# Token-ordered rows gathered by the experts, and a written-out opening of both attentions

## The chip, the cores and the metric

The kernel runs on one core of a Trainium2 chip. The metric is the device time of one execution in microseconds (us), lower is better. The engines are PE (TensorE, matrix products), DVE (VectorE), ACT (ScalarE), POOL (GpSimd) and SP (SyncE, which here only issues DMAs). They run their own instruction lists side by side and meet at semaphores.

## What is computed

Four sentences of 1024 tokens with 256 features go through two layers. Layer 0 is a cross attention over 64 context rows (16 heads of 64) and a quantised gated MLP. Layer 1 is a cross attention over the same context (60 and 4 keys, two softmaxes) and a mixture of experts. Only the forms that the change touches are shown:

```python
x = x + _L0_xattn_ref(_layernorm(x), ctx, ...)
x = x + _L0_ffn_ref(_layernorm(x), ...)
x = x + _L1_xattn_ref(_layernorm(x), ctx, ...)
x = x + _L1_ffn_ref(_layernorm(x), Wr, br, W1, b1, W2, b2)
# _L1_ffn_ref: 8 experts, each token goes to its best 2
scores = einsum('bsd,de->bse', x, Wr) + br
_, topk_idx = top_k(scores, 2)
weights = softmax(where(chosen, scores, -inf))
out += (relu(xi @ W1[i] + b1[i]) @ W2[i] + b2[i]) * weights[..., i:i+1]   # i = 0..7
```

## The kernel before

Tokens are worked on in 32 tiles of 128 (NT = 32). Each engine's order of work is written out by hand in a function per stage; a stage ends with a barrier of all engines.

**Attention** (`attention`, from line 467; used twice). For tile t the steps are: `norm` (ACT, line 633), `turn_x` (PE transposes, 573), `high_x` (ACT, 639) and `rest_x` (DVE, 717) which split it in two float16 halves, `scores` (PE, 585), `take_scores` (ACT copy out of PSUM, 644), `maxima` (DVE, 712), `subtract` (POOL, 927), `exps` (ACT, 654), `sums` and `inverses` (DVE, 730 and 735), `normalise` (POOL, 927), `turn_probs` (PE, 596), `high_p`/`rest_p` (650 and 723), `output` (PE, 607), `residual` (DVE, 740), `add_bias` (POOL, 940). All engines run `step(k)` for k from -4 on; in step k the tiles k+4 (norm), k+3 (scores), k+2 (exps), k (turning of probabilities) and k-1 (output) are in work. For k < 0 (`opening(k)`) `turn_x`, `high_x` and `rest_x` come first in the step. So ACT's order at the start is norm 0, high 0, norm 1, high 1, take_scores 0, norm 2, high 2, take_scores 1, exps 0, norm 3 and so on: the norm of tile 2 stands behind the copy of the scores of tile 0. In layer 0 DVE also does a piece of the MLP's weight quantisation in each step (`levels(k)`, lines 794 to 828) for k from -2 to 29.

**Routing** (`route`, from line 1686). Tiles are taken in 8 chunks of 4. ACT normalises a tile into the payload `pay` (line 1860), PE turns it and makes the scores, DVE picks the best two (`choose`), and `place` computes softmax weights and then, from a count inside the chunk (`rank`, two matmuls) and a running total, the position of each row in a list per expert. POOL then issues, for each tile and each of its two experts, one indirect DMA (line 1803) that scatters 128 rows of 1040 bytes from `pay` into `xs` in device memory: 64 in all. A payload buffer is used again when its scatters have landed. Besides, the 16 halves of the experts' second weights are loaded by SP (1756), scaled by ACT (`high`, 1870) and DVE (`low`, 1946); a half's buffer is one of four. At the end SP writes pad rows behind each expert's list (line 1772, 16 DMAs), and DVE makes a table of tiles.

**Experts** (`experts`, from line 2072). 32 tiles of 256 rows of one expert and 4 tiles that mix two spans of 128 (the last has one): 36 tiles and 71 spans. Step k of PE: `turn_x(k+2)`, `up(k+1)`, `down(k)`. Step k of DVE: `rest_x(k+2)`, `weigh(k-1)` (2275, 2283), `keep_meta(k)` (2243 to 2249), `take_meta(k+1)` (2235), `split_h(k+1)` (2263, 2265). SP loads the rows of tile k+3 with one direct DMA (2141) into the row buffer that tile k+1 used, once that tile is turned and its meta is taken. POOL's `add(i)` issues one indirect DMA per 128 rows (2308) which adds weighted rows into the output in device memory; each waits until the one before it has landed (`need(pool, added, 16 * (Q * i + q))`). `keep_meta(i)` rewrites the index buffer of tile i-2 and so waits until that tile's adds have landed (`need(dve, added, 16 * Q * (i - 1))`).

Of the kernel before, what the change touches and what calls it, by code (L numbers as in the profile page):

```python
# [50 lines left out]
CAP = T + TR  # L51
# [4 lines left out]
NTL = ND + NM  # L56
EPS = 1e-5
# [399 lines left out]
def in_steps_by(eng, n, lead, lag, u, step):  # L457

    for k in range(-lead, u):
        step(k, k % u)  # L460
    with eng.Fori(1, n // u - 1, 1) as i:
        for j in range(u):
            step(u * i + j, j)
    for k in range(n - u, n + lag):
        step(k, k % u)


def attention(nc, tag, groups, bias_in, x_res, mv, rstd, nmr, stats, ident, M, VW, unscale, experts_w=None, ssq=None, w1=None, totals=None,
# [7 lines left out]
    with Scope(nc, tag) as s:  # L476
# [16 lines left out]
        ve, sd = (x[:, :, :, :].rearrange("p j h g -> p (j h g)")[:, 0:SOON] for x in (mx, sm))  # L493
        mv_r, ve_r, sd_r, rs_r = (s.sem(n) for n in ("mv_r", "ve_r", "sd_r", "rs_r"))
# [65 lines left out]
        def _(pe):  # L560
# [50 lines left out]
            def step(k, j):  # L611
                if opening(k):
                    turn_x(k + 4, j % 2)
# [4 lines left out]
                if there(k + 4, NT) and not opening(k):  # L618
                    turn_x(k + 4, j % 2)
# [7 lines left out]
            in_steps_by(nc.tensor, NT, 4, 1, NS, step)  # L627

        @block.scalar
        def _(act):  # L630
# [72 lines left out]
            in_steps_by(nc.scalar, NT, 4, 0, NS, step)  # L703
# [4 lines left out]
        def _(dve):  # L708
# [153 lines left out]
            def step(k, j):  # L862
                if opening(k):
                    rest_x(k + 4, j % 2)
# [12 lines left out]
                if quant and -2 <= k < 30:  # L877
                    levels(k)
# [6 lines left out]
                if there(k + 4, NT) and not opening(k):  # L885
                    rest_x(k + 4, j % 2)
# [25 lines left out]
            for k in range(-4, NT + 2):  # L912
# [10 lines left out]
        def _(pool):  # L923
# [29 lines left out]
            in_steps_by(nc.gpsimd, NT, 4, 0, NS, step)  # L953
# [732 lines left out]
def route(nc, w, router, b1T, eid, x_res, mv, rstd, nmr, ident, w2, ssq, sums, unscale, xs, acc, table):  # L1686
# [3 lines left out]
    NB = 4  # L1690
    NK = NT // TK
    NS = 4
    HIGHS = ((),) + 5 * ((1, 3),) + 2 * ((0, 1, 3),)
    with Scope(nc, "rt") as s:
# [56 lines left out]
        def _(sp):  # L1751
# [11 lines left out]
            for q in range(NS, 2 * E):  # L1763
                load_half(q)
            sp.wait_ge(cst, CONSTS)
            for q in range(TR // P):
                sp.dma_start(xs[E * CAP + q * P:E * CAP + (q + 1) * P, :], pad[:, :]).then_inc(padded, 16)
            sp.wait_ge(cnt_r, 1)
            for e in range(E):
                n = nc.sync.value_load(cnt[0:1, e:e + 1], min_val=0, max_val=T)  # L1770
                for q in range(TR // P):
                    sp.dma_start(xs[bass.ds(n + (e * CAP + q * P), P), :], pad[:, :]).then_inc(padded, 16)
            sp.wait_ge(padded, 16 * (E + 1) * (TR // P))
# [3 lines left out]
        def _(pool):  # L1777
# [3 lines left out]
            g.iota(base[:, :], pattern=[[CAP, E]], base=0, channel_multiplier=0,  # L1781
# [5 lines left out]
            g.memset(whole[:, E:E + 1], 0.0).then_inc(cst, 1)  # L1787
# [5 lines left out]
            pool.wait_ge(cst, 10)  # L1793
            g.affine_select(out=tri[:, :], in_=tri[:, :], compare_op=ALU.is_gt, fill=0.0, base=0,
                            pattern=[[1, P]], channel_multiplier=-1).then_inc(cst, 1)
            g.memset(run[:, :], 0.0).then_inc(cst, 1)

            last_row = g.to_reg(E * CAP - 1)
            for t in range(NT):
                c, i = divmod(t, TK)  # L1800
                pool.wait_ge(meta_r, c + 1)
                for k in range(2):
                    g.indirect_dma_start(out=xs[:, :], out_offset=bass.IndirectOffsetOnAxis(ap=pos[c % NB][:, i, k:k + 1], axis=0),
                                         in_=pay[c % NB][:, i, :], in_offset=None, bounds_check=last_row,
                                         oob_is_err=True).then_inc(sent[t % (NB * TK)], 16)
            for j in range(NB * TK):
                pool.wait_ge(sent[j], 32 * len(range(j, NT, NB * TK)))

        @block.tensor
        def _(pe):  # L1810
# [29 lines left out]
            for t in range(NT):  # L1840
# [7 lines left out]
                if t % TK == 2 and t > TK:  # L1848
                    rank(t // TK - 1)
# [577 lines left out]
```

## Time and profile before

| | |
|---|---|
| median of 3 runs | 1417.27 us (1416.7 to 1419.04) |
| the profiled execution | 1416.92 us, its span 1415.2 us |
| mean granted clock of TensorE | 0.909 |
| PE busy | 1213.5 us (86%) |
| DVE, ACT, POOL busy | 1025.3, 801.6, 522.6 us |

The profile is one execution. Times in its rows are microseconds from the start of the span. A row of the timeline has start, duration, engine, line, operation, output and inputs, a count where several were merged, and in brackets how long the engine had been idle before it and what ended that. The attentions begin at 67.7 and at 647.3, the routing runs from 877.8 to 988.6, and the experts from there to the end.

### The profile page before, as it was taken

Reading aid. Unit: us, or ns where it says so; the run is one execution under the profiler, and the core shown is the slowest. Engines: PE = TensorE matmul, PEld = TensorE weight load, DVE = VectorE, ACT = ScalarE, POOL = GpSimd, SP = SyncE. Lnnn points to the kernel's source line nnn. Section 1 sums busy time; section 2 is a strip of 40 time slices with the busy share of each in tenths; the row PEclk is TensorE's granted clock in tenths of the full one; section 3 lists DMA queues with packets and bytes.
Section 4 is the critical chain, followed back from the end, with each engine's and each line's share of the span. In section 5 each row is a group of like instructions: output and inputs, shape, how many; then the busy total and the mean of one; then the engine's idle time right before and its main releaser. Section 6 shows DMA issues by size and latency. Waiting matters only on the chain. (4 is left out here: it accounts for less than half of the span.)

```text
span 1415.2 us, 28369 instructions
## 1 busy us (share of the span) xinstructions
PE 1213.5 (86%) x8633; PEld 921.3 (65%) x8634; DVE 1025.3 (72%) x2058; ACT 801.6 (57%) x1212; POOL 522.6 (37%) x423
## 2 busy tenths in 40 slices
PE   8779999958998676997999997730999999999995
PEld 4437777743433465783676676730788888888874
DVE  5868999887989595785889887964466656665633
ACT  3646565565599597555888786630444433443341
POOL 2057777700000000003888874674123232323322
PEclk9889999999999557999999999555899999999998
DMA  6010000000034774001232323455222323232210
GB/s 228 8 64 2 0 0 0 1 1 1 0 148 184 258 249 160 1 1 49 83 98 89 119 89 107 160 190 170 70 48 45 56 45 49 43 56 43 48 29 7
DMA packets 61447, 106.06 MB, mean 75 GB/s; under 512 B 7488, under 2 KB 48704, under 8 KB 60736
## 3 DMA queue, kind: packets, MB, share of 16 engines
q1 hardware_dynamic: 48080, 88.24, 19.3%
q0 software_dynamic: 13296, 16.92, 6.3%
q8 instruction: 38, 0.62, 0.2%
q14 instruction: 33, 0.27, 0.1%
HBM read 66.96 MB, written 39.10 MB: 75 GB/s over the span
## 5 line engine op out<-in xcount | busy, mean ns | idle before, releaser
L2308 POOL DMA_INDIRECT out<-ex_yo,ex_mt x71 | 116.1, 1635 | 314.3 <-DVE ex_yo L2283 171.0
L2217 ACT ACTIVATE ex_hT<-ex_ps_h,e_b1T,e_unscale 128x256 f32<-128x256 f32 (+1 forms) x312 | 143.9, 545 | 113.5 <-PE ex_ps_h L2174 113.5
L2174 PE MATMUL ex_ps_h<-ex_xT_hi,a_arena 128*128 128x256 f16 (+1 forms) x1248 | 203.4, 265 | 0.5 <-issue 0.4
L607 PE MATMUL at_ps_y<-c_VW,at_pT_hi 128*128 (+1 forms) x1024 | 171.2, 273 | 3.5 <-DVE main_x_res L740 3.5
L927 POOL TENSOR_TENSOR at_sc<-at_sc,at_ri 128x960 f32<-128x960 f32 (+1 forms) x96 | 145.2, 1526 | 69.2 <-DVE at_ri L735 68.5
L2174 PE MATMUL ex_ps_h<-ex_xT_lo,a_arena 128*128 128x256 f16 (+1 forms) x624 | 164.6, 264 | 0.0
L585 PE MATMUL at_ps_s<-a_arena,at_xnT_hi 128*128 (+1 forms) x512 | 159.1, 394 | 4.3 <-issue 4.3
L2187 PE MATMUL ex_ps_y<-a_arena,ex_hT_hi 128*128 x568 | 154.9, 273 | 4.7 <-DVE ex_hT_lo L2265 4.1
L2187 PE MATMUL ex_ps_y<-e_w_lo,ex_hT_hi 128*128 x568 | 154.9, 273 | 0.0
L2187 PE MATMUL ex_ps_y<-a_arena,ex_hT_lo 128*128 x568 | 154.9, 273 | 0.0
L927 POOL TENSOR_TENSOR at_sc<-at_sc,at_mx 128x960 f32<-128x960 f32 (+1 forms) x96 | 134.1, 1411 | 25.9 <-DVE at_mx L712 25.8
L1164 PE MATMUL gm_bank<-f_xq,f_wide 128*128 (+1 forms) x576 | 129.7, 386 | 11.9 <-DVE f_xq L1256 7.0
L607 PE MATMUL at_ps_y<-c_VW,at_pT_lo 128*128 (+1 forms) x512 | 139.6, 273 | 0.0
L2174 PEld LDWEIGHTS ex_ps_h<-ex_xT_hi,a_arena 128*128 x1248 | 121.7, 98 | 19.0 <-issue 1.9
L644 ACT COPY at_sc<-at_ps_s 128x1024 f32<-128x1024 f32 x64 | 64.7, 1010 | 120.7 <-PE at_ps_s L585 120.6
L712 DVE TENSOR_REDUCE at_mx<-at_sc 128x16 f32<-128x960 f32 (+1 forms) x96 | 79.3, 854 | 50.6 <-ACT at_sc L644 50.5
L1164 PEld LDWEIGHTS gm_bank<-f_xq,f_wide 128*128 128x128 f16 x576 | 56.1, 99 | 85.3 <-issue 8.4
L607 PEld LDWEIGHTS at_ps_y<-c_VW,at_pT_hi 128*128 128x128 f16 x1024 | 99.8, 98 | 15.2 <-issue 4.2
L2208 ACT ACTIVATE ex_xT_hi<-ex_ps_t 128x512 f16<-128x512 f32 (+1 forms) x36 | 21.3, 591 | 150.6 <-PE ex_ps_t L2159 150.6
L585 PE MATMUL at_ps_s<-a_arena,at_xnT_lo 128*128 (+1 forms) x256 | 100.4, 392 | 0.0
L2263 DVE CAST ex_hT_hi<-ex_hT 128x1024 f16<-128x1024 f32 (+1 forms) x72 | 52.9, 735 | 57.5 <-ACT ex_hT L2217 57.4
L2254 DVE SCALAR_TENSOR_TENSOR ex_xT_lo<-ex_ps_t,ex_xT_hi 128x512 f16<-128x512 f32 (+1 forms) x36 | 24.6, 684 | 91.2 <-ACT ex_xT_hi L2208 91.2
(350 smaller groups left out, 2779.1 us busy)
## 6 DMA issues: line engine op xcount, KB each, us to landing
at_half<-in_L_ffn_W SPq DMA_DIRECT2D x32, 512.0 KB, 4.0
up_scratch<-gm_stg SPq DMA_DIRECT2D x16, 768.0 KB, 3.2
gm_stg<-up_scratch SPq DMA_DIRECT2D x16, 768.0 KB, 4.3
ex_row<-xs SPq DMA_DIRECT2D x32, 260.0 KB, 3.0
rt_stage<-in_L_ffn_W SPq DMA_DIRECT2D x16, 512.0 KB, 5.1
main_x_res<-in_x SPq DMA_DIRECT2D x8, 512.0 KB, 12.6
out<-main_x_res SPq DMA_DIRECT2D x8, 512.0 KB, 6.4
xs<-rt_pad SPq DMA_DIRECT2D x18, 130.0 KB, 2.3
```

The source lines that it names most:

```text
L585: last = nc.tensor.matmul(ps_s[j][:, c * CH:(c + 1) * CH], a[:, d, :], b[:, d, bass.ds(off + c * CH, CH)], start=(n == 0), stop=(n == 3 * ...
L607: last = nc.tensor.matmul(ps_y[:, 0:D], a[j][:, n, :], b[:, bass.ds(off + n * D, D)], start=(n == 0 and i == 0), stop=(n == NP - 1 and i = ...
L644: nc.scalar.copy(sc[j][:, :, :], ps_s[j % 2][:, :].rearrange("p (h k) -> p h k", h=H)).then_inc(ev_r, 1)
L712: last = nc.vector.tensor_reduce(mx[:, j, :, g], sc[j][:, :, lo:hi], AX.X, ALU.max)
L927: last = nc.gpsimd.tensor_tensor(part, part, what[:, j, :, g].unsqueeze(2).to_broadcast([P, H, hi - lo]), op)
L1164: last = nc.tensor.matmul(ps[:, o, :], a[:, d, o * P:(o + 1) * P], b[:, d, bass.ds(c0, CH)], start=(n == 0), stop=(n == 3 * DT - 1))
L2174: last = nc.tensor.matmul(ps_h[:, n, at], a[:, bass.ds(e * WN + d * HID + n * P, P)], b[:, d, at], start=(m == 0), stop=(m == 3 * DT - 1))
L2187: last = nc.tensor.matmul(ps_y[j][:, q, :], a[:, n, q * P:(q + 1) * P], b[:, bass.ds(e * WN + n * D, D)], start=(n == 0 and m == 0), stop= ...
L2217: last = nc.scalar.activation(hT[:, n, at], ps_h[:, n, at], ACT.Relu, bias=b1T[:, bass.ds(e * HT + n, 1)], scale=unscale[:, 0, bass.ds(e, 1)])
L2254: nc.vector.scalar_tensor_tensor(out=xT_lo[j][:, :, at], in0=ps_t[:, :, at], scalar=XN_SCALE, in1=xT_hi[j][:, :, at], op0=ALU.mult, op1=AL ...
L2263: nc.vector.tensor_copy(hT_hi[j][:, part, at], hT[:, part, at]).then_inc(hhi_r, 1)
L2308: nc.gpsimd.indirect_dma_start(out=acc[:, :], out_offset=bass.IndirectOffsetOnAxis(ap=mt[j][:, q, 1:2].bitcast(U32), axis=0), in_=yo[j][:, ...
```

## The change

Two things are changed.

1. Rows are written once, in token order: SP writes each chunk's payload with one direct DMA. The positions are computed after the last chunk for all tiles together, then inverted into a list `slot` ("which row goes to place p of span n") with one-hot matrices and 64 matmuls. The experts' rows are fetched by POOL with one indirect DMA per 128 rows, ahead of the adds in its list; SP loads none. No pad rows behind the lists.
2. The attentions' steps with k < 0 are written out: norms 2 and 3 and the loading of Exp's table stand ahead of ACT's first copy of scores; POOL adds all four biases first; `levels` runs two steps later.

```diff
 # attention: PE
-                if opening(k):
-                    turn_x(k + 4, j % 2)
+            turn_x(0, 0)
+            for t in range(3):
+                turn_x(t + 1, (t + 1) % 2)
+                scores(t, t % 2)
+            in_steps_by(nc.tensor, NT, 1, NS, step)
 # attention: ACT
+            norm(0, 0)
+            norm(1, 1)
+            high_x(0, 0)
+            norm(2, 0)
+            high_x(1, 1)
+            norm(3, 1)
+            nc.scalar.activation(warm[:, :], unscale[:, 0:1], ACT.Exp)
+            take_scores(0, 0)
+            high_x(2, 0)
+            take_scores(1, 1)
+            high_x(3, 1)
+            exps(0, 0)
+            take_scores(2, 2)
+            exps(1, 1)
 # attention: DVE
-                if quant and -2 <= k < 30:
-                    levels(k)
+                if quant and k < NT:
+                    levels(k - 2)
+            rest_x(0, 0)
+            rest_x(1, 1)
+            maxima(0, 0)
+            rest_x(2, 0)
+            maxima(1, 1)
+            rest_x(3, 1)
+            sums(0, 0)
+            inverses(0, 0)
+            maxima(2, 2)
 # attention: POOL
+            for t in range(4):
+                add_bias(t)
+            subtract(0, 0)
+            subtract(1, 1)
+            normalise(0, 0)
+            subtract(2, 2)
 # route: SP
+            for c in range(NK):
+                sp.wait_ge(xn_r, TK * (c + 1))
+                sp.wait_ge(meta_r, c + 1)
+                sp.dma_start(xs[(TK * c + 1) * P:(TK * (c + 1) + 1) * P, :].rearrange("(i p) d -> p i d", p=P), pay[c % NB][:, :, :]
+                             ).then_inc(sent[c % NB], 16)
+                for q in range(NS + highs_to(c), min(NS + highs_to(c + 1), 2 * E)):
+                    load_half(q)
-            for e in range(E):
-                n = nc.sync.value_load(cnt[0:1, e:e + 1], min_val=0, max_val=T)
-                for q in range(TR // P):
-                    sp.dma_start(xs[bass.ds(n + (e * CAP + q * P), P), :], pad[:, :]).then_inc(padded, 16)
 # route: POOL
-            for t in range(NT):
-                c, i = divmod(t, TK)
-                pool.wait_ge(meta_r, c + 1)
-                for k in range(2):
-                    g.indirect_dma_start(out=xs[:, :], out_offset=bass.IndirectOffsetOnAxis(ap=pos[c % NB][:, i, k:k + 1], axis=0),
-                                         in_=pay[c % NB][:, i, :], ...)
 # route: PE, after the last chunk
+            def to_slots(g):
+                pe.wait_ge(lane_r, g + 1)
+                pe.wait_ge(slot_r, g + 1)
+                for i in range(GR):
+                    last = nc.tensor.matmul(ps_i[:, 0:2 * SLOTS], in_lane[:, GR * g + i, :], in_slot[g % 3][:, i, :, :],
+                                            start=(g == 0 and i == 0), stop=(g == NG - 1 and i == GR - 1))
 # route: ACT, after the last chunk
+            for g in range(NG):
+                act.wait_ge(spot_r, g + 1)
+                nc.scalar.activation(in_slot[g % 3][:, :, 1, :], in_slot[g % 3][:, :, 1, :], ACT.Copy,
+                                     scale=lane[:, 0:1]).then_inc(slot_r, 1)
 # route: DVE, place(c) ends after the copy of the token numbers
-                dve.wait_ge(rank_mm, 2 * (c + 1))
-                link_on(v.tensor_copy(tot[:, :, :], ...))
-                for e in range(E):
-                    last = v.tensor_tensor_scan(incl[:, :, e], ...)
-                ...
-                v.tensor_copy(pos[c % NB][:, :, :], posf[:, :, :]).then_inc(meta_r, 1)
 # route: DVE, after the last chunk, behind the positions of all tiles (NG = 4, GR = 16, SLOTS = 71)
+            def spread(g):
+                mine = slice(GR * g, GR * g + GR)
+                at = in_slot[g % 3]
+                v.tensor_tensor(in_lane[:, mine, :], line[:, :].unsqueeze(1).to_broadcast([P, GR, P]),
+                                part_f[:, 0, mine].unsqueeze(2).to_broadcast([P, GR, P]), ALU.is_equal).then_inc(lane_r, 1)
+                need(dve, slot_mm, g - 2)
+                then(v.tensor_tensor(at[:, :, 1, :], line[:, 0:SLOTS].unsqueeze(1).to_broadcast([P, GR, SLOTS]),
+                                     part_f[:, 1, mine].unsqueeze(2).to_broadcast([P, GR, SLOTS]), ALU.is_equal))
+                t0 = GR * g % NT
+                v.tensor_tensor(at[:, :, 0, :], at[:, :, 1, :],
+                                turn_no[:, t0:t0 + GR].unsqueeze(2).to_broadcast([P, GR, SLOTS]), ALU.mult).then_inc(spot_r, 1)
 # experts: SP's load(i, j) and its steps are gone; POOL
+            def fetch(i, j):
+                need(pool, t_r, i - 1)
+                need(pool, meta_r, i - 1)
+                for q in range(rows_of(i).stop):
+                    n = 2 * i + q
+                    nc.gpsimd.indirect_dma_start(out=row[j][:, q, :], out_offset=None, in_=xs[:, :],
+                                                 in_offset=bass.IndirectOffsetOnAxis(ap=slot[:, n:n + 1].bitcast(U32), axis=0),
+                                                 bounds_check=last_sent, oob_is_err=True).then_inc(row_in[j], 16)
-            in_pairs(nc.gpsimd, 0, 0, add)
+            for i in range(3):
+                fetch(i, i % 2)
+            for k in range(NTL + 1):
+                if there(k + 3, NTL):
+                    fetch(k + 3, (k + 3) % 2)
+                if there(k - 1, NTL):
+                    add(k - 1, (k - 1) % 2)
```

## Rows read from the trace of the kernel before

**Rows 1.** The profile's page, part 1: busy us, share of the span, instructions.

```profile
PE 1213.5 (86%) x8633; PEld 921.3 (65%) x8634; DVE 1025.3 (72%) x2058; ACT 801.6 (57%) x1212; POOL 522.6 (37%) x423
```

**Rows 2.** Two stages: length, busy of PE, PEld, DVE, ACT, POOL; clock, DMA share, GB/s.

```profile
67.70:106.80 39.10, 28.98 (x127) 14.64 (x128) 23.16 (x35) 18.25 (x28) 20.37 (x15) 0.80 0.19 64
...
1017.70:1343.00 325.30, 325.14 (x2981) 291.71 (x2980) 198.28 (x325) 132.78 (x269) 97.93 (x60) 1.00 0.29 48
```

**Rows 3.** Timeline of POOL in the experts.

```profile
1017.76 1.80 POOL L2308 DMA_INDIRECT out<-ex_yo,ex_mt  x1 [37.94 <-DVE ex_yo L2283]
...
1056.63 1.54 POOL L2308 DMA_INDIRECT out<-ex_yo,ex_mt  x1 [4.28 <-DMA out<-ex_yo,ex_mt]
1061.55 1.62 POOL L2308 DMA_INDIRECT out<-ex_yo,ex_mt  x1 [3.38 <-DVE ex_yo L2283]
1067.30 1.54 POOL L2308 DMA_INDIRECT out<-ex_yo,ex_mt  x1 [4.12 <-DMA out<-ex_yo,ex_mt]
...
1323.40 1.83 POOL L2308 DMA_INDIRECT out<-ex_yo,ex_mt  x1 [3.96 <-DVE ex_yo L2283]
...
1394.37 1.54 POOL L2308 DMA_INDIRECT out<-ex_yo,ex_mt  x1 [2.70 <-DMA out<-ex_yo,ex_mt]
```

**Rows 4.** Timeline of DVE in one step of the experts.

```profile
1061.08 0.22 DVE L2243 SCALAR_TENSOR_TENSOR ex_first<-ex_meta,e_eid 128x2 f32<-128x2 f32 x1 [0.42 <-issue]
...
1061.58 0.18 DVE L2235 COPY ex_meta<-ex_row 128x8 f32<-128x8 f32 x1
1062.39 0.70 DVE L2263 CAST ex_hT_hi<-ex_hT 128x1024 f16<-128x1024 f32 x1 [0.63 <-ACT ex_hT L2217]
```

**Rows 5.** Timeline of DVE and POOL in the routing.

```profile
910.35 0.18 DVE L1960 TENSOR_TENSOR rt_scores<-rt_ps_r,e_brb 128x32 f32<-128x32 f32 x1
...
916.52 2.47 DVE L1946 SCALAR_TENSOR_TENSOR e_w_lo<-rt_stage,rt_wsc,a_arena 128x1024 f16<-128x1024 f32 x2
...
916.77 1.87 POOL L1803 DMA_INDIRECT xs<-rt_pay,rt_pos  x1 [0.31 <-issue]
...
918.91 0.18 DVE L1960 TENSOR_TENSOR rt_scores<-rt_ps_r,e_brb 128x32 f32<-128x32 f32 x1
918.95 0.97 POOL L1803 DMA_INDIRECT xs<-rt_pay,rt_pos  x1 [0.30 <-issue]
...
921.81 0.16 DVE L1990 COPY rt_pay<-rt_tok 128x4 uint32<-128x4 uint32 x1
```

**Rows 6.** The scatters of line 1803 alone: from the end of issue to landing.

```profile
DMA to landing us min/median/max: 2.4/3.0/7.1
```

**Rows 7.** Timeline where routing ends: SP's pads, PE's first turning in the experts.

```profile
970.26 13.66 SPq L1772 DMA_DIRECT2D xs<-rt_pad  x16
...
991.48 1.11 PE L2159 MATMUL ex_ps_t<-main_ident,ex_row 128*128 128x128 f32 x4 [25.38 <-DMA ex_row<-xs]
```

**Rows 8.** Groups by line: busy us, mean ns of one, idle before.

```profile
L1466 DVE TENSOR_TENSOR a_arena<-gm_gq,gm_sq 128x1536 f32<-128x1536 int16 x16 | 28.0, 1749 | 14.4 <-ACT gm_sq L1453 14.4
```

**Rows 9.** Timeline of attention 0's opening: POOL, ACT, DVE, PE.

```profile
77.16 0.72 POOL L940 TENSOR_TENSOR main_x_res<-main_x_res,at_bias 128x256 f32<-128x256 f32 x1 [43.93 <-ACT at_xn L633]
77.86 1.89 POOL L927 TENSOR_TENSOR at_sc<-at_sc,at_mx 128x1024 f32<-128x1024 f32 x1
...
81.69 1.15 ACT L654 ACTIVATE at_sc<-at_sc,c_unscale 128x1024 f32<-128x1024 f32 x1
...
83.39 0.53 PE L573 MATMUL at_ps_xT<-main_ident,at_xn 128*128 128x128 f32 x2 [4.05 <-ACT at_xn L633]
...
84.71 1.21 DVE L730 TENSOR_REDUCE at_sm<-at_sc 128x16 f32<-128x1024 f32 x1
...
106.76 1.04 PE L596 MATMUL at_ps_p<-main_ident,at_sc 128*128 128x128 f32 x8
...
113.06 1.04 PE L596 MATMUL at_ps_p<-main_ident,at_sc 128*128 128x128 f32 x8
```

**Rows 10.** Timeline of PE, attention 1: probabilities of tile 2 are turned.

```profile
682.20 1.04 PE L596 MATMUL at_ps_p<-main_ident,at_sc 128*128 128x128 f32 x8
```

More of the change, by code:

```diff
@@ L56 @@
 NTL = ND + NM
+SLOTS = 2 * ND + NH
 EPS = 1e-5
@@ L454, in _, with in_steps_by @@
             nc.scalar.activation(sd[:, :], ve[:, :], ACT.Sqrt).then_inc(b, 1)
-def in_steps_by(eng, n, lead, lag, u, step):
-    for k in range(-lead, u):
+def in_steps_by(eng, n, lag, u, step):
+    for k in range(u):
         step(k, k % u)
@@ L617, in step @@
                     column_sums(k // NS)
-                if there(k + 4, NT) and not opening(k):
+                if there(k + 4, NT):
                     turn_x(k + 4, j % 2)
@@ L884, in step @@
                     total(k // NS)
-                if there(k + 4, NT) and not opening(k):
+                if there(k + 4, NT):
                     rest_x(k + 4, j % 2)
@@ L2020, in _ @@
                     inner_scales()
[L2021 to L2028 removed]
+                lows(highs_to(m), highs_to(m + 1))
+            dve.wait_ge(rank_mm, 1)
+            dve.wait_ge(xn_r, NT)
+            dve.wait_ge(acc_in, 16 * E)
+            then(v.tensor_copy(tot[:, :, :], ps_c[1][:, 0:NT * E].rearrange("p (t e) -> p t e", e=E)))
+            for e in range(E):
+                last = v.tensor_tensor_scan(incl[:, :, e], ones[:, 0:NT], tot[:, :, e], 0.0, ALU.mult, ALU.add)
+            then(last)
+            v.tensor_tensor(after[:, :, :], incl[:, :, :], tot[:, :, :], ALU.subtract)
+            then(v.tensor_copy(cnt[:, :], incl[:, NT - 1, :]))
+            dve.wait_ge(rank_mm, 2)
+            v.tensor_tensor(after[:, :, :], ps_c[0][:, 0:NT * E].rearrange("p (t e) -> p t e", e=E), after[:, :, :], ALU.add)
             v.tensor_scalar(nti[:, 0, :], cnt[:, :], 8, None, ALU.logical_shift_right)
@@ new lines, in _ @@
+            then(v.tensor_tensor(begin[:, 1, :], begin[:, 1, :], begin[:, 0, :], ALU.subtract))
+            then(v.tensor_tensor(incl[:, :, :], incl[:, :, :], begin[:, 1, :].unsqueeze(1).to_broadcast([P, NT, E]), ALU.mult))
+            then(v.tensor_tensor(after[:, :, :], after[:, :, :], incl[:, :, :], ALU.add))
+            for i in range(2):
+                last = v.tensor_tensor(oh[:, i, :, :], oh[:, i, :, :], after[:, :, :], ALU.mult)
+            then(last)
+            then(v.tensor_reduce(spot[:, :], oh[:, :, :, :].rearrange("p n t e -> p (n t) e"), AX.X, ALU.add))
@@ L2074, in experts @@
+            dve.wait_ge(slot_mm, NG)
+            then(v.tensor_copy(lane_v[:, :], ps_i[:, SLOTS:2 * SLOTS]))
+            v.scalar_tensor_tensor(out=slot[:, :], in0=ps_i[:, 0:SLOTS], scalar=float(P), in1=lane_v[:, :],
+                                   op0=ALU.mult, op1=ALU.add)
+def experts(nc, b2, b1T, eid, x_res, w1, w2, unscale, ident, xs, acc, table, slot):
     Q = TR // P
@@ L2134, in _ @@
         def _(sp):
-            def load(i, j):
-                rows = TR if not mixed(i) else P
-                need(sp, t_r, i - 1)
-                need(sp, meta_r, i - 1)
-                for n, q0, q1 in runs(i):
-                    r = look_up(nc.sync, 0, n, E * CAP // rows)
-                    sp.dma_start(row[j][:, q0:q1, :], xs[bass.ds(r * rows, rows), :].rearrange("(q p) d -> p q d", p=P)
-                                 ).then_inc(row_in[j], 16)
-            def step(k, j):
-                if there(k + 3, NTL):
-                    load(k + 3, (j + 1) % 2)
-            load(0, 0)
             sp.dma_start(b2s, b2.unsqueeze(0).to_broadcast([P, E, D])).then_inc(b2_in, 16)
-            in_pairs(nc.sync, 2, 0, step)
         @block.tensor
```

202 lines of the change are left out of this document (91 added, 111 removed).

## The prediction

> **What bounds the kernel now.** First the page's busy shares: PE is busy 86% of the span [rows 1], so the question is where PE waits, and for whom. The stages show that the experts, 325 us of them, have PE busy without a gap (325.14 of 325.30 us) at clock 1.00 [rows 2]. The first 39 us of attention 0 have PE busy 29 us at clock 0.80 [rows 2], and the routing has PE waiting for its end: before the first turning in the experts PE was idle 25.38 us, until a DMA landed [rows 7]. Next, POOL's timeline in the experts. Its 37% [rows 1] look harmless, but they are a chain. Each indirect add waits until the one before has landed: issue at 1061.55, the next at 1067.30, so 5.75 us each, and the second of the tile is followed 4.92 us later by the next tile's first [rows 3]. From the first add of tile 0 (1017.76) to that of tile 28 (1323.40) a tile takes 305.64 / 28 = 10.92 us [rows 3]. That is PE's pace, and POOL's two adds fill nearly all of it. The reader is to see there that POOL has no room in time, though it has in busy share.
>
> **Part 1: the experts' fetch on POOL.** Removed: one direct DMA of SP per tile. Added: two indirect DMAs per tile on POOL, in its list ahead of the adds. In step k POOL now does fetch(k+3), then add(k-1). fetch(k+3) waits for DVE's take_meta(k+1). take_meta(k+1) stands in DVE's list behind keep_meta(k), which waits until the adds of tile k-2 have landed; and those were issued in POOL's step k-1, behind fetch(k+2), which waited for take_meta(k). So a ring closes, once per tile:
>
> - keep_meta's start to take_meta's end: 1061.08 to 1061.76, 0.68 us [rows 4];
> - DVE to POOL: some 0.3 us, the gap between two of POOL's DMAs [rows 5];
> - two fetches. The trace has no gather; the nearest row is the scatter of the same 1040-byte rows, 0.97 us with 0.30 before the next, so 2 x 1.27 = 2.54 us [rows 5]. Least: they are not under 0.97 each. Most: 1.87 + 0.30 each, 4.3 us, as beside DVE's work at 916.77;
> - the first add until the second starts: 5.75 us in mid-stage while SP's row load runs, and 1.54 + 2.70 = 4.24 at the end, where none does [rows 3]. The fetches are issued earlier now, so I take 4.75, nearer to the second;
> - the second add until DVE may go on: add at 1056.63, keep_meta at 1061.08, so at most 4.45 us [rows 3, 4]. I take that; least 4.24.
>
> Sum: 0.68 + 0.3 + 2.54 + 4.75 + 4.45 = 12.72 us against 10.92, so 1.8 us more per tile. With all least values (fetches 2.54) 12.0, 1.1 more; with all most (4.3, 5.75, 4.45) 15.5, 4.6 more. The ring binds from keep_meta(2) on, and until the mixed tiles, whose steps are longer by themselves: about 30 rounds. Cost: 30 x 1.8 = 54 us (33 to 138). What hid POOL's adds was that nobody in DVE's step waited long for them; that cover goes. Behind keep_meta DVE has take_meta and split_h queued, behind them PE's down and, through the row buffers, PE's turn_x. The row's own landing has no slack for a lag either: take_meta ends at 1061.76, plus 0.3 + 1.27 + 0.97 + 3.0 [rows 5, 6] gives 1067.3, and PE turns the next tile 10.9 us after the last, about 1067.9.
>
> The Trainium skill has a rule that speaks against the change: "SBUF — State Buffer", section "SBUF: two separate sides", says that descriptors of a DMA issued by GpSimd are written through a port pair that VectorE can lock, and that DMAs issued by SP are immune. The trace agrees in kind: 1.87 us for a scatter beside line 1946's work, 0.97 otherwise [rows 5]. It is the second rival below.
>
> **Part 1: the routing.** Removed from POOL: 64 scatters. Removed from DVE per chunk: the positions. A chunk of DVE takes 918.91 - 910.35 = 8.56 us; choose and the kept part of place take 921.97 - 918.91 = 3.06, two lows 2.47 [rows 5], so 3.0 go and 5.5 stay. But a half's buffer now sets the pace: a low frees it, the load lands about 5 us later, then ACT's high and the rest of the chunk take some 3.7 us, then 3.06 and 1.25 of DVE; two chunks per round of 13 us, so 6.5 each, and more in the last two with three halves each. From the first scores at 884.6 I get the last chosen at about 941 and the last low at 948, where before the last positions came near 969. (The load, the 3.7 us and 884.6 are estimates from the length of the whole stage.) No pads: SP's 16 of them, 970.26 to 983.92 [rows 7], are gone. Added on DVE behind the last low: the positions of all tiles, some 45 small operations, 10.5 us by the 0.17 to 0.7 us of the like [rows 4, 5]; then `spread`, four times one operation of 2048 elements and two of 1136. Such an operation of 1536 takes 1749 ns [rows 8], 1.14 ns each, so 2.3 + 2 x 1.3 = 4.9, four times 19.6; then ACT's scaling, 16 matmuls and two small operations, 4.4. End: 948 + 10.5 + 19.6 + 4.4 = 982.5. First fetch + 0.3, two fetches 2.24, landing 3.0: PE turns the first tile at about 988, before at 991.48 [rows 7]. So -3.5; the loads now share with writes of 532 KB, and I take -2 (-12 to +10). The direct writes of the chunks on SP are queued ahead of the loads they delay; that is in the range.
>
> **Part 2: the openings.** PE's order stays; the norm of tile 2 no longer waits for the copy of scores 0, so the waits before turn_x (4.05 us at 83.39 [rows 9]) go. Next late is POOL. It begins at 77.16, and I leave that, as nothing of its cause is moved. Now it adds four biases first: 77.16 + 4 x 0.71 = 80.0; subtract 1.89, exps 1.15, sums 1.21 and the inverse 0.25, normalise 1.89 (rows 9 for all but the inverse, an estimate): 86.4. PE turns the probabilities of tile 0 then, and those of tile 2 two steps of 6.30 us later [rows 9], 99.1, against 106.76: 7.7 us. PE still has gaps of over 2 us and may run part of it at the lower of its two clocks, as the mean 0.80 of now shows [rows 2]; I take 6.5 (0 to 10). Attention 1 by the same 31.4 us from its start at 647.3: 678.7 plus 0.5 for its split groups, 679.2 against 682.20 [rows 10]: 3 us (0 to 6). The extra table load lies in ACT's wait for scores 0. `levels`, moved two steps, ends at k = 31, where DVE has no maxima: nothing; if that cover failed, under 1 us.
>
> **Sum.** 1416.92 (profiled; 0.35 under the median) - 6.5 - 3 - 2 + 54 = 1459.4, with the 0.35 about 1460 us. PE's busy share falls with it.
>
> **Rivals.** *The ring does not close* (0.13): fetches and adds go through in under 10.92 us. Then 1416.9 - 6.5 - 3 - 2 = 1405, faster. It decides at a ring of 10.92; against it the least values make 12.0. Break-even with the 11.5 us gained is at 11.3. *DVE holds up the fetches* (0.14): fetches are issued just when DVE makes CAST and its partner at 1062.39 [rows 4], each takes 1.87 as above, the ring 14.5: 30 x 3.6 = 108, 1513 us. *A weak ring* (0.10), 11.3 to 12.0: 1416 to 1438. *The openings don't do what they say* (0.05), POOL's late start eats the gain and the ring holds: 1469. The forecast itself, a ring of 12.0 to 13.4, has 0.58: 1438 to 1480.
>
> **Numbers.** Range 1415 to 1515: below it lies the first rival, above it the far part of the second. 0.2% is about what can be told from no change here (2.8 us). Faster 0.15 (first rival and an edge of the weak ring), same 0.02, slower 0.83.
>
> **What would show it.** In the new trace: adds of one tile to the next about 12.7 us apart from tile 2 to tile 31, POOL idle for DMAs landing and for line 2235; DVE idle before line 2243 for an add's landing, where now it is 0.42 us of issue; PE no longer at 325 of 325 us but idle near 2 us per tile before line 2159 or 2187. The third turning of probabilities near 99 and 31.5 us after attention 1's start. DVE's last routing operation 20 to 35 us behind its last low, and PE's first turning within 12 us of where it was. Wrong: if PE stays without gaps in the experts, the ring is hidden and the sign is wrong; if the fetches are far from 0.97 us, the size is.

## The result, and the profile after

The kernel after takes 1509.79 us (median of 9 runs, 1507.37 to 1528.94), the kernel before 1418.06 in the runs beside it (median of 10): a ratio of 1.0663 with a 95% interval of 1.0628 to 1.0699. It is 92 us slower; the forecast was 42 us slower, 1460. Sign and range held, the size did not. In some executions of these kernels the preparation ahead of attention 0, which no edit touches, takes some 17 us longer: of the profiled ones that of weave_only, narrow_tt and no_openings, where PE's first turning comes at 84.6 to 85.0 us, elsewhere at 66.2 to 68.8.

Page of the kernel after, part 1: busy times, share of the span, instructions.

```profile
PE 1251.7 (83%) x8669; PEld 934.8 (62%) x8670; DVE 1018.8 (68%) x1946; ACT 806.6 (53%) x1218; POOL 571.6 (38%) x430
```

PE's share fell from 86% [rows 1] to 83% although it was busy 38 us longer. 35 of these lie in the experts, where both kernels do 3718 matmuls (436.94 us after, 401.75 before): the granted clock was 0.94 in mid-stage (below), where before it was 1.00 [rows 2].

First, where the time lies. These are PE's turnings of one line each, with their first and last start: the first chunk's in the routing (before, then after) and the experts' (after).

```profile
L1818 PE MATMUL rt_ps_t<-main_ident,rt_pay x64: 273/422/477, 878.5 to 960.9; 128*128 128x128 f32 x64
```

```profile
L1846 PE MATMUL rt_ps_t<-main_ident,rt_pay x64: 272/421/477, 869.0 to 931.0; 128*128 128x128 f32 x64
...
L2194 PE MATMUL ex_ps_t<-main_ident,ex_row x142: 272/273/477, 978.5 to 1464.7; 128*128 128x128 f32 x142
```

Everything ahead of the routing: 869.0 against 878.5, 9.5 us less. The routing, first turning to the experts' first: 109.5 against 991.5 [rows 7] - 878.5 = 113.0, 3.5 less. The experts, first turning to the span's end: 1508.4 - 978.5 = 529.9 against 1415.2 - 991.5 = 423.7, 106.2 more. Sum 93.2, the difference of the spans. Both gains came; all of the loss is in the experts.

One round there, kernel after, timeline of DVE and POOL (start, duration, what; in brackets idle time before and what ended it):

```profile
1097.60 1.63 POOL L2354 DMA_INDIRECT out<-ex_yo,ex_mt  x1 [0.30 <-issue]
...
1102.33 1.57 POOL L2354 DMA_INDIRECT out<-ex_yo,ex_mt  x1 [3.09 <-DMA out<-ex_yo,ex_mt]
...
1106.81 0.22 DVE L2278 SCALAR_TENSOR_TENSOR ex_first<-ex_meta,e_eid 128x2 f32<-128x2 f32 x1 [3.76 <-DMA out<-ex_yo,ex_mt]
...
1107.32 0.17 DVE L2270 COPY ex_meta<-ex_row 128x8 f32<-128x8 f32 x1
...
1108.17 1.23 DVE L2300 TENSOR_TENSOR ex_hT_lo<-ex_hT,ex_hT_hi 128x1024 f16<-128x1024 f32 x1
1108.31 2.06 POOL L2345 DMA_INDIRECT ex_row<-xs,e_slot  x1 [4.41 <-DVE ex_meta L2270]
...
1110.06 1.23 DVE L2300 TENSOR_TENSOR ex_hT_lo<-ex_hT,ex_hT_hi 128x1024 f16<-128x1024 f32 x1
1110.67 1.53 POOL L2345 DMA_INDIRECT ex_row<-xs,e_slot  x1 [0.30 <-issue]
1112.51 1.62 POOL L2354 DMA_INDIRECT out<-ex_yo,ex_mt  x1 [0.30 <-issue]
```

The ring is there to be read: first add 1097.60, second 4.73 later; 4.48 after it DVE's line 2278 (keep_meta), which had waited 3.76 us for that landing, where before it had waited 0.42 for nothing that the profile shows [rows 4]; 0.68 to the end of take_meta (1107.49); 0.82 to the first fetch; 4.20 to the next first add. Together 14.91. From the first fetch at 1034.52 to that at 1424.86 there are 27 tiles, 14.46 us each, against 10.92 before [rows 3].

The same stretch (1034 to 1425), kernel after: its waits (total us, times, longest), and then its busy times from 1017 to 1300 (length, then PE, PEld, DVE, ACT, POOL, clock).

```profile
POOL ex_row L2345 <- DVE ex_meta L2270: 112.1, 28, 4.4
...
DVE ex_first L2278 <- DMA out<-ex_yo,ex_mt: 94.5, 27, 4.4
...
PEld ex_ps_t L2194 <- DMA ex_row<-xs,e_slot: 63.1, 22, 4.0
```

```profile
1017.00:1300.00 283.00, 235.22 (x1954) 197.52 (x1951) 127.62 (x217) 86.87 (x176) 132.43 (x78) 0.94 0.22 36
```

POOL waits 4 us a tile for DVE's take_meta, DVE 3.5 us for POOL's adds to land, and PE is the one that loses by it: 235.22 of 283 us busy where it had no gap before [rows 2]. The clock of 0.94 makes its own work longer too, but into gaps: the ring sets the pace, not PE.

### The profile page after: what moved, and what is told of

Same layout as the page of the kernel before. It is cut to its first block and busy times, and to the rows that moved or that the text cites. A ratio compares the mean times of both kernels' runs of the same rounds, so it can differ in the third digit from the quotient of the medians.

```text
span 1508.4 us, 27882 instructions
## 1 busy us (share of the span) xinstructions
PE 1251.7 (83%) x8669; PEld 934.8 (62%) x8670; DVE 1018.8 (68%) x1946; ACT 806.6 (53%) x1218; POOL 571.6 (38%) x430
## 5 line engine op out<-in xcount | busy, mean ns | idle before, releaser
L2209 PE MATMUL ex_ps_h<-ex_xT_hi,a_arena 128*128 128x256 f16 (+1 forms) x1248 | 225.3, 284 | 9.7 <-issue 8.6
L2345 POOL DMA_INDIRECT ex_row<-xs,e_slot x71 | 112.2, 1581 | 261.7 <-DVE ex_meta L2270 147.1
L2209 PE MATMUL ex_ps_h<-ex_xT_lo,a_arena 128*128 128x256 f16 (+1 forms) x624 | 175.5, 283 | 0.0
L2354 POOL DMA_INDIRECT out<-ex_yo,ex_mt x71 | 120.8, 1701 | 137.8 <-DMA out<-ex_yo,ex_mt 106.1
L2209 PEld LDWEIGHTS ex_ps_h<-ex_xT_hi,a_arena 128*128 x1248 | 129.7, 105 | 41.4 <-issue 17.5
```

The lines of the kernel that those rows point to most:

```text
L2209: last = nc.tensor.matmul(ps_h[:, n, at], a[:, bass.ds(e * WN + d * HID + n * P, P)], b[:, d, at], start=(m == 0), stop=(m == 3 * DT - 1))
L2345: nc.gpsimd.indirect_dma_start(out=row[j][:, q, :], out_offset=None, in_=xs[:, :], in_offset=bass.IndirectOffsetOnAxis(ap=slot[:, n:n + 1] ...
L2354: nc.gpsimd.indirect_dma_start(out=acc[:, :], out_offset=bass.IndirectOffsetOnAxis(ap=mt[j][:, q, 1:2].bitcast(U32), axis=0), in_=yo[j][:, ...
```

## The experiments

Theory: the loop keep_meta, take_meta, fetch, add closes through DVE's order and paces the experts. Rivals: the gathers on POOL cost by themselves, whatever they wait for; the row's landing or DMA traffic does it. The experts are compared by the length of their own stage, which has none of those 17 us, from PE's first turning to the end: before 423.7, after 529.9.

**1. The openings alone (open_only).** The kernel before with part 2 and nothing of part 1; its diff is the part headed "attention" in the change above.

> The kernel before with the openings of both attentions alone (part 2; no fetch on POOL, no rows in token order). In the trace after, attention 0 turned its third probabilities 7.2 us earlier than before, 1.2 of which it already had at its first turning, so it gained 6.0; and the routing began 9.4 us earlier in all. If the two parts add up, this kernel is 8 to 10 us under the kernel before, 1409. If part of those 9.4 us came from elsewhere in the program (the order of the stages, data in other places), it is only 3 to 6 under, 1413.

1407.08 us (10 runs) beside 1416.63, ratio 0.9915 (0.9876 to 0.9953): 9.5 us faster. PE's third turning of probabilities in attention 0, and in attention 1:

```profile
100.91 1.04 PE L593 MATMUL at_ps_p<-main_ident,at_sc 128*128 128x128 f32 x8
...
674.11 1.04 PE L593 MATMUL at_ps_p<-main_ident,at_sc 128*128 128x128 f32 x8
```

Counted from each attention's first turning (68.8 and 641.3; before 68.4 and 648.1) that is 32.1 and 32.8 us, before 38.4 and 34.1 [rows 9, 10]: 6.3 us in attention 0, 1.3 in attention 1. That is 7.6 of the 9.5; the rest is spread over the stages behind (1.4 of it in the routing, 111.6 us against 113.0), and no run says why. The experts' stage is 423.3, untouched.

**2. The openings undone (no_openings).** The kernel after without part 2.

> The kernel after with the attentions' openings as before (part 1 alone). If the two parts add up, it is 9 to 10 us over the kernel after, 1519. If the openings change when the later stages start and so what collides in them, it differs from that by more than 4 us.

Two runs, 1519.9 and 1537.35, the profiled one (1537.35) with the 17 us more ahead of attention 0. The other is 10 us over the kernel after, and so is the profiled one less its 17 us; the experts' stage is 530.6 (after 529.9). The parts add up, as far as two runs tell.

**3. The ring cut at one place (take_before_keep).**

```diff
+                if there(k + 1, NTL):
+                    take_meta(k + 1, (j + 1) % 2)
                 if there(k, NTL):
                     keep_meta(k, j)
                 if there(k + 1, NTL):
-                    take_meta(k + 1, (j + 1) % 2)
                     split_h(k + 1, (j + 1) % 2)
```

> The kernel after, in DVE's step take_meta(k+1) stands ahead of keep_meta(k), so the fetch no longer waits for the landing of the adds; both fetches stay on POOL ahead of add(k-1). Theory (a ring through DVE's order: keep_meta 0.68, DVE to POOL 0.82, two fetches 4.17, first add to second 4.7, second add to keep_meta 4.5, 14.9 us a tile): the ring opens, a tile falls to 10.9 to 11.3 us and PE has no gap; 1510 - 30 x 3.6 to 4.0 = 1390 to 1405. Rival 1 (fetches on POOL are too slow beside DVE whatever they wait for, POOL has 4.2 + 4.7 + 1.9 = 10.8 of its own work a tile and the row lands late): 12 to 13 us a tile, 1430 to 1455. Rival 2 (the gathers take room of the DMA engines or slow PE): 14 us or more a tile, over 1480.

1402.97 us (10 runs) beside 1416.63, ratio 0.9903 (0.9854 to 0.9952). Two lines swapped give back all but 1 us of the loss in the experts. Timeline of POOL, and the busy times from 1017 to 1300:

```profile
1102.87 1.10 POOL L2346 DMA_INDIRECT ex_row<-xs,e_slot  x1 [1.90 <-DVE ex_meta L2270]
1104.27 1.11 POOL L2346 DMA_INDIRECT ex_row<-xs,e_slot  x1 [0.30 <-issue]
1105.68 1.62 POOL L2355 DMA_INDIRECT out<-ex_yo,ex_mt  x1 [0.30 <-issue]
1110.37 1.57 POOL L2355 DMA_INDIRECT out<-ex_yo,ex_mt  x1 [3.07 <-DMA out<-ex_yo,ex_mt]
...
1017.00:1300.00 283.00, 283.00 (x2595) 254.83 (x2594) 169.24 (x282) 115.70 (x234) 142.52 (x104) 1.00 0.29 48
```

The fetch follows take_meta, which now follows weigh, and no longer an add's landing. POOL does the same four DMAs a tile and PE has no gap: 283.00 of 283.00 us, clock 1.00, stage 424.6. The fetches also fell to 1.1 us each: both now begin before DVE's TENSOR_TENSOR does (1104.49, with keep_meta and a CAST ahead of it), a point that experiment 8 takes up. Both rivals fall: gathers on POOL and their traffic (48 GB/s in mid-stage, as before [rows 2]) cost the experts 1 us in all once nothing waits in a ring for them. Against open_only (1407.08), which has the same openings, this kernel has the new routing besides: 4.1 us.

**4. The same ring without any gather (ring_before).** The kernel before with one wait more: POOL's add(i) waits until SP has issued the load of tile i+4.

```diff
                     sp.dma_start(row[j][:, q0:q1, :], xs[...]).then_inc(row_in[j], 16)
+                sp.sem_inc(asked, 1)
...
             def add(i, j):
+                pool.wait_ge(asked, min(i + 5, NTL) if isinstance(i, int) else i + 5)
                 pool.wait_ge(yo_r, i + 1)
```

> The kernel before, rows sorted and loaded by SP's direct DMAs as ever, with one wait more: POOL's add(i) waits until SP has issued the load of tile i+4. That closes the same ring (adds landed, keep_meta, take_meta, load, add) without any gather. Theory (the closed ring costs, whoever fetches): 0.68 + DVE to SP and SP to POOL 0.8 to 1.6 + first add to second 5.7 + second add to keep_meta 4.45 = 11.6 to 12.4 us a tile against 10.9: 1417 + 30 x 0.7 to 1.5 = 1438 to 1462. Rival (only the two gathers on POOL cost, the order does not): no change, 1417.

1439.61 us (4 runs) beside 1418.2, ratio 1.011 (1.0003 to 1.0216). The interval all but reaches 1, so the stage decides: 448.8 against 423.7. The tile takes 11.90 us (18 tiles, first adds from 1113.24 to 1327.41). Its waits from 1100 to 1330:

```profile
POOL out L2310 <- SPq L2143: 108.9, 20, 5.6
...
DVE ex_first L2244 <- DMA out<-ex_yo,ex_mt: 71.6, 19, 4.0
```

POOL waits for SP's load, DVE for POOL's landing: the order alone costs 25 us of stage, without a gather in the program.

**5. The second fetch behind the first add (weave_only).** The kernel after; POOL's step is fetch of half 0, add 0, fetch of half 1, add 1.

```diff
...
-                if there(k + 3, NTL):
-                    fetch(k + 3, (k + 3) % 2)
-                if there(k - 1, NTL):
-                    add(k - 1, (k - 1) % 2)
+                for q in range(Q):
+                    fetch(k + 3, q)
+                    add(k - 1, q)
```

> The kernel after, in which POOL's step is fetch of the first half, first add, fetch of the second half, second add; DVE's order as it was, so the ring stays closed through keep_meta, but the second fetch lies in the 3.1 us that POOL waits for the first add's landing. Theory (ring): 0.68 + 0.82 + 2.36 + 4.7 + 4.5 = 13.1 us a tile, 1510 - 30 x 1.8 = 1456. Rival (PE waits for the row's landing, not for the ring: the second half lands about 3 us later behind the first add): the tile stays at 14.9 or grows to 16; 1510 to 1540.

1484.33 us (4 runs, 1473.28 to 1490.54); the profiled one, 1490.43, is about 1473 without the 17 us ahead of attention 0. Stage 493.3, 36.6 us shorter; forecast 54. A tile takes 13.6 us (20 tiles from 1098.53), not 13.1, though less at both ends of the stage. Timeline of one round:

```profile
1106.04 0.47 PEld L2194 LDWEIGHTS ex_ps_t<-main_ident,ex_row 128*128 128x128 f32 x4
...
1107.51 0.69 DVE L2289 SCALAR_TENSOR_TENSOR ex_xT_lo<-ex_ps_t,ex_xT_hi 128x512 f16<-128x512 f32 x1 [2.08 <-ACT ex_xT_hi L2243]
...
1110.45 0.22 DVE L2278 SCALAR_TENSOR_TENSOR ex_first<-ex_meta,e_eid 128x2 f32<-128x2 f32 x1 [0.41 <-issue]
...
1111.89 1.39 POOL L2347 DMA_INDIRECT ex_row<-xs,e_slot  x1 [5.00 <-DVE ex_meta L2270]
```

keep_meta (line 2278) no longer waits for a landing (0.41, issue), so the ring of the theory has become shorter than another one: row landed, PE's turning, line 2289, weigh, keep_meta, take_meta, next fetch. Both loops share take_meta.

**6. Both cuts (take_first_woven).** take_meta(k+1) first in DVE's step, and the woven POOL.

> The kernel after with both cuts: take_meta(k+1) is the first thing in DVE's step k, ahead of rest_x and weigh, and POOL's step is fetch of the first half, first add, fetch of the second half, second add. In weave_only, keep_meta no longer waited for adds but a second loop paced the tile at 13.6 us: second half's landing, PE's turning, rest_x, weigh, keep_meta, take_meta, first fetch. If that reading is right, take_meta at the head of the step cuts this loop too, the tile is at PE's 10.9 us, and the time is 1400 to 1405, the same as take_before_keep (1403), since PE has no gap left to lose. If instead the second fetch behind the first add lands too late whatever DVE does, a tile takes 11.5 us or more and the time is over 1420.

1410.66 us (8 runs), ratio 0.996 (0.9941 to 0.9978). The second loop is cut as expected (a tile takes 10.98 us from 1063.49 to 1129.39), but it is 7.7 us slower than take_before_keep, not the same. Its busy times:

```profile
1017.00:1300.00 283.00, 281.46 (x2561) 249.89 (x2559) 171.21 (x283) 113.37 (x230) 166.78 (x103) 1.00 0.29 47
```

1.5 us of gaps and 2561 matmuls where the other did 2595 in the same time, 1.3% fewer at the same clock; the stage is 430.4. Why is open.

**7. DVE's split held until the fetches are asked for (hold_split).** The ring stays closed.

```diff
             def fetch(i, j):
...
+                pool.sem_inc(asked, 1)
...
             def split_h(i, j):
                 need(dve, y_mm, i - 1)
+                dve.wait_ge(asked, i + 3 if not isinstance(i, int) else min(i + 3, NTL))
```

> The kernel after, in which DVE's split_h(k+1) (CAST and TENSOR_TENSOR) waits until both fetches of tile k+3 are issued; the ring stays closed. If DVE's operations stretch the fetches (2.06 and 1.51 us beside them, 1.01 alone at the stage's start), they fall to about 1.0 each, the ring from 14.9 to 13.4, and the time by 30 x 1.5 = 45 to 1465, as long as the held split does not come late for PE. If the fetch's length is its own (mid-stage rows, scattered reads), the fetches stay at 2.06 and 1.5, and the time stays at 1510 or rises by up to 30 x 1 us, since DVE's split starts 3 us later.

1504.65 us (4 runs): 5 us less, not 45. Timeline of one round:

```profile
1106.29 1.25 POOL L2346 DMA_INDIRECT ex_row<-xs,e_slot  x1 [4.11 <-DVE ex_meta L2270]
1107.84 1.76 POOL L2346 DMA_INDIRECT ex_row<-xs,e_slot  x1 [0.30 <-issue]
1109.91 2.13 POOL L2356 DMA_INDIRECT out<-ex_yo,ex_mt  x1 [0.30 <-issue]
...
1106.72 0.69 DVE L2299 CAST ex_hT_hi<-ex_hT 128x1024 f16<-128x1024 f32 x1 [1.26 <-POOLq L2349]
1107.45 1.23 DVE L2301 TENSOR_TENSOR ex_hT_lo<-ex_hT,ex_hT_hi 128x1024 f16<-128x1024 f32 x1
```

The hold did not hold: POOL's queue counted up 0.43 us after the first fetch began, before the second had begun, and DVE was free again. The stretch moved to the next DMAs: 1.25 + 1.76 + 2.13 = 5.14 us against 2.06 + 1.53 + 1.62 = 5.21 in the kernel after. The expectation was wrong on what the edit does, and the run alone leaves the cause open.

**8. Which operation of DVE (narrow_both, narrow_cast, narrow_tt).** In the kernel after, from tile 2 on, CAST and TENSOR_TENSOR of split_h are cut to 4 of 256 columns, both or one of them. The edit of narrow_both (narrow_cast has `ca, ta = few, at`, narrow_tt `ca, ta = at, few`):

```diff
-                    nc.vector.tensor_copy(hT_hi[j][:, part, at], hT[:, part, at]).then_inc(hhi_r, 1)
+                    few = at if isinstance(i, int) and i < 2 else slice(0, 4)
+                    ca, ta = few, few
+                    nc.vector.tensor_copy(hT_hi[j][:, part, ca], hT[:, part, ca]).then_inc(hhi_r, 1)
...
-                    nc.vector.tensor_tensor(hT_lo[j][:, part, at], hT[:, part, at], hT_hi[j][:, part, at],
+                    nc.vector.tensor_tensor(hT_lo[j][:, part, ta], hT[:, part, ta], hT_hi[j][:, part, ta],
```

> The kernel after with both operations of DVE's split_h (the CAST to the high part, the TENSOR_TENSOR that makes the low part) cut to 4 of 256 columns from tile 2 on; this leaves out most of the split, so its time shows only what DVE's work beside the fetches costs. If DVE's operations stretch POOL's issues, both fetches take about 1.05 us, as at the stage's start, and the ring is 0.68 + 0.82 + 2.7 + 4.7 + 4.5 = 13.4 us a tile: 1510 - 30 x 1.2 to 1.5 = 1465 to 1474. If the 2.06 and 1.51 us are the gathers' own price in mid-stage, they stay, and the time stays at 1505 to 1510.

> The kernel after with the CAST of split_h alone cut to 4 of 256 columns from tile 2 on (leaves out most of the high part); the TENSOR_TENSOR stays whole. If the CAST is what holds the fetches up, both fall to 1.0 to 1.1 us and the time to about 1470. If it is the TENSOR_TENSOR (two inputs, 1.23 us), the first fetch, which begins beside it, stays at 1.5 to 2.1 us, and the time at 1495 to 1510.

> The kernel after with the TENSOR_TENSOR of split_h alone cut to 4 of 256 columns from tile 2 on (leaves out most of the low part); the CAST stays whole. If the TENSOR_TENSOR is what holds the fetches up, both fall to 1.0 to 1.1 us and the time to about 1470. If it is the CAST (0.69 us, twice), one of the two fetches stays 0.5 to 1 us longer, and the time at 1490 to 1510.

narrow_both: 1470.06 us (2 runs), stage 489.6, a tile 13.01 us (10 tiles from 1087.50). narrow_cast: 1485.3 (1 run), 10 us under the range expected, stage 508.0. narrow_tt: 1486.36 (1 run, with the 17 us more ahead of attention 0), stage 489.6, a tile 12.97 us (10 tiles from 1100.30). By stages, the narrow TENSOR_TENSOR alone gives as much as both. Timeline of narrow_tt, then of narrow_cast:

```profile
1113.47 1.09 POOL L2347 DMA_INDIRECT ex_row<-xs,e_slot  x1 [4.10 <-DVE ex_meta L2270]
1114.87 1.05 POOL L2347 DMA_INDIRECT ex_row<-xs,e_slot  x1 [0.30 <-issue]
...
1113.43 0.76 DVE L2300 CAST ex_hT_hi<-ex_hT 128x1024 f16<-128x1024 f32 x1
```

```profile
1114.43 1.54 POOL L2347 DMA_INDIRECT ex_row<-xs,e_slot  x1 [4.16 <-DVE ex_meta L2270]
1116.27 1.05 POOL L2347 DMA_INDIRECT ex_row<-xs,e_slot  x1 [0.30 <-issue]
...
1113.77 1.22 DVE L2302 TENSOR_TENSOR ex_hT_lo<-ex_hT,ex_hT_hi 128x1024 f16<-128x1024 f32 x1
...
1115.12 1.23 DVE L2302 TENSOR_TENSOR ex_hT_lo<-ex_hT,ex_hT_hi 128x1024 f16<-128x1024 f32 x1
```

The second fetches, beside nothing or with 0.08 us of a TENSOR_TENSOR to go (1116.35 - 1116.27), take 1.05 us. A TENSOR_TENSOR with 0.56 us to go (1114.99 - 1114.43) adds 0.49. In the kernel after, the first fetch meets one with 1.09 us to go (1109.40 - 1108.31) and takes 1.01 more than 1.05; the second meets one with 0.62 to go and takes 0.48 more. This is also how narrowing the CAST gives back 21.9 us of stage: behind a narrow CAST the TENSOR_TENSOR starts sooner and less of it is left. In this round the two fetches take 1.54 + 1.05 instead of 2.06 + 1.53 us; in the mean of 31 rounds they fall, with their gaps, from 3.92 to 3.37 us, and the tile from 14.44 to 13.79.

The CAST looks harmless in narrow_tt, 1.09 us beside a whole one, but there the fetch begins 0.04 us after it (and the CAST takes 0.76 instead of 0.69). Other rows show more. The first two are of narrow_tt, the rest of the kernel after:

```profile
1047.80 0.69 DVE L2300 CAST ex_hT_hi<-ex_hT 128x1024 f16<-128x1024 f32 x1
1047.87 1.58 POOL L2347 DMA_INDIRECT ex_row<-xs,e_slot  x1 [3.74 <-DVE ex_meta L2270]
```

```profile
1195.90 1.09 POOL L2345 DMA_INDIRECT ex_row<-xs,e_slot  x1 [3.84 <-DVE ex_meta L2270]
1195.94 1.23 DVE L2300 TENSOR_TENSOR ex_hT_lo<-ex_hT,ex_hT_hi 128x1024 f16<-128x1024 f32 x1
...
1241.04 1.05 POOL L2345 DMA_INDIRECT ex_row<-xs,e_slot  x1 [0.30 <-issue]
1241.67 0.92 DVE L2298 CAST ex_hT_hi<-ex_hT 128x1024 f16<-128x1024 f32 x1 [0.64 <-ACT ex_hT L2252]
```

- DVE first: a fetch that begins 0.07 us or more after the start of a CAST or of a TENSOR_TENSOR is held by either, in every such row. It ends 0.9 to 1.0 us after that operation's end, 0.96 here (1.58 us, with 0.62 of the CAST to go), 0.98 and 0.97 for the TENSOR_TENSORs above; where little is left, it takes its 1.05; and a second CAST can hold it once more (2.29 us at 1295.57 in the kernel after).
- A CAST that begins inside a fetch: one that starts 0.43 us into it holds up its end (1.25 us in hold_split above). One that starts 0.63 us into it waits itself, 0.92 us instead of 0.69, and the fetch takes 1.05.
- A TENSOR_TENSOR that begins inside a fetch: neither waits. At 0.04 us behind the fetch's start it takes 1.23 as ever, and the fetch 1.09.

No run was made for the CAST; this is read from rows of runs made for something else. That narrow_tt gives as much as narrow_both says only that its CASTs began where they held nothing.

The Trainium skill has a rule for this, of the port pair that VectorE and GpSimd share ("SBUF — State Buffer", section "Who interferes with whom"): an operation of VectorE with two inputs in SBUF contends with a GpSimd instruction that reads SBUF, a cast can take the pair too, and whoever issues first has it for the whole instruction while the other is blocked. With DVE first these rows agree for both operations (0.49 us more for 0.56 to go, 1.58 us with 0.62 of a CAST to go), and with the fetch first they agree for the CAST (0.92 instead of 0.69). With the fetch first they do not for the TENSOR_TENSOR (1.23, not held). The same section reports a probe in which a copy stalled DMAs and tensor_tensor did not; here TENSOR_TENSOR delays POOL's indirect DMAs, and the measurement decides.

## Why the prediction was right in sign and wrong in size

- **The ring**: right. Every link that it named is in the trace, cutting it at one link (take_before_keep) gives 105 of the 106 us of stage back, and closing it without a gather (ring_before) costs 25.
- **The two adds**: right, 4.73 and 4.48 against 4.75 and 4.45 (in the mean of 31 rounds 4.79 and 4.27).
- **keep_meta to take_meta**: 0.68, as forecast.
- **DVE to POOL, the first mis-sized term**: 0.3 forecast, 0.82 measured. The 0.30 was the gap between two DMAs that POOL issues back to back; behind a wait for DVE the DMA started 0.82 us after DVE's operation had ended, in every round. 30 x 0.5 = 16 us.
- **The two fetches, the second and larger**: 2.54 forecast, 4.20 measured (3.92 in the mean), 30 x 1.4 to 1.7 = 41 to 50 us. The price of an undisturbed fetch was right (1.05 + 0.30, twice: 2.7, as narrow_tt shows; at the stage's start they took 1.01). What failed is the choice of the undisturbed value: take_meta releases the fetch and split_h at one moment, on the same engine's list, so that a TENSOR_TENSOR is running when a fetch begins, in most rounds. The row for the disturbed case was there (1.87 us beside line 1946 [rows 5]) and was used as an upper bound and for a rival. With the measured terms: 0.68 + 0.82 + 4.20 + 4.73 + 4.48 = 14.9, in the mean 14.46; 30 x (14.46 - 10.92) = 106.
- So the **rival "DVE holds up the fetches"** came true, with a ring of 14.5 and 1513 us, and it should have been the forecast. That it meets 14.46 so well is luck: its fetches were 0.4 too long (4.3 against 3.92) and its 0.3 from DVE to POOL 0.5 too short. Shown by the stages: of the 106.2 us, 529.9 - 489.6 = 40.3 go with the TENSOR_TENSOR; the other 65.9 are the ring with undisturbed fetches, of 12.97 us a tile in those ten tiles and 13.1 over thirty (forecast 12.72, 54 us).
- **30 rounds**: right; the first fetches of a step stand in an even row from 1019.35 to 1439.24, 29 tiles.
- **Routing**: 3.5 us forecast from the sum and 2 taken, 3.5 measured. By its steps, each less the 9.5 us by which the routing began sooner: last low at 938.5 forecast, 939.5 measured; positions 10.5 against 9.9; `spread` 19.6 against 19.3; slots made at 973.0 against 972.7. The last scores were chosen at 935.9 instead of 931.5, which cost nothing, since the lows were later. Two small errors cancel behind that: the first fetch began 1.2 us after the slots were made, not 0.3, and took 1.38; and the landing of 3.0 us [rows 6] was counted from the end of an issue, while it counts from its start (PE turns 2.92 us after the second fetch's start at 975.58).

The rows for it, kernel after, timeline of DVE, of POOL's first fetch and of PE's first turning:

```profile
935.82 3.67 DVE L1986 SCALAR_TENSOR_TENSOR e_w_lo<-rt_stage,rt_wsc,a_arena 128x1024 f16<-128x1024 f32 x3
939.41 0.42 DVE L2046 COPY rt_tot<-rt_ps_c 128x256 f32<-128x256 f32 x1
...
949.27 2.29 DVE L2098 TENSOR_TENSOR main_x_res<-rt_line,rt_part_f 128x2048 f16<-128x2048 f32 x1
...
972.46 0.23 DVE L2117 SCALAR_TENSOR_TENSOR e_slot<-rt_ps_i,rt_lane_v 128x71 int32<-128x71 f32 x1
...
973.90 1.38 POOL L2345 DMA_INDIRECT ex_row<-xs,e_slot  x1 [103.64 <-SPq L81]
975.58 1.01 POOL L2345 DMA_INDIRECT ex_row<-xs,e_slot  x1 [0.30 <-issue]
...
978.50 1.12 PE L2194 MATMUL ex_ps_t<-main_ident,ex_row 128*128 128x128 f32 x4 [6.35 <-DMA ex_row<-xs,e_slot]
```

- **Openings**: attention 0 forecast 6.5, measured 6.0 (third turning, below, 32.4 us after the first, before 38.4); over the whole stretch to attention 1 it is 7.1. Attention 1 forecast 3, measured 1.3 (672.55 - 639.8 = 32.8 us, before 34.1): it was taken to reach its third turning as attention 0 does, 31.4 us after its start, and did not. Another 1.2 us lie ahead of attention 0 in this execution. Together 9.5, as forecast, and open_only has the same 9.5; but the two places that the forecast named gave 7.3 of it (7.6 in open_only), so the agreement of the total is partly luck. (The step of 86.4 + 12.6 is 99.0, not 99.1.)

```profile
99.56 1.04 PE L593 MATMUL at_ps_p<-main_ident,at_sc 128*128 128x128 f32 x8
...
672.55 1.04 PE L593 MATMUL at_ps_p<-main_ident,at_sc 128*128 128x128 f32 x8
```

- The sum with the right terms: 1417 - 9.5 - 3.5 + 106 = 1510.

## What to carry to other kernels

A DMA that moves onto an engine's list joins every wait in that list: follow it round, across the engines, until it meets itself, and ask which link can be cut by order alone. Here one swap of two lines in DVE's list makes the kernel with the change 1403 us instead of 1510, 14 under the kernel before. And price an operation by the row that has the same neighbours: what releases it usually releases its neighbour too.

## What the runs showed of the hardware

- A gather of 128 rows of 1040 bytes by POOL takes 1.01 to 1.09 us of issue alone, as much as the scatter of the same rows (0.97), and lands 2.8 to 4.6 us after its start (median 3.4).
- A fetch that begins while a TENSOR_TENSOR of DVE with two inputs in SBUF, or a CAST in SBUF, is running ends 0.9 to 1.0 us after that operation: 1.54 us with 0.56 to go, 2.06 with 1.09, 1.58 with 0.62 of a CAST.
- With the fetch first, a TENSOR_TENSOR is not held (1.23 us, begun 0.04 us behind the fetch); a CAST begun 0.43 us into the fetch lengthens the fetch (1.25 us), and one begun 0.63 us into it is lengthened itself (0.92 us instead of 0.69).
- POOL's first DMA after a wait for DVE begins 0.8 us after DVE's operation has ended (1107.49 to 1108.31), where back to back the gap is 0.30.
- A semaphore that POOL's queue counts up behind two indirect DMAs is counted before the second has begun: 1106.72 for DVE's release, 1107.84 for the second fetch. It can't be used to say that they were issued.
